# Two placed buffers, an in-place residual sum and an earlier transpose in a three-stage transformer block on one core

## The chip, the cores and the metric

The kernel runs on one core of a Trainium2 chip. The metric is the device time of one execution in microseconds (us). Three runs of the kernel before gave 2734.79, 2732.38 and 2726.05 us; their median is 2732.38.

## What is computed

The reference applies four residual blocks to 128 sequences of 64 tokens with 160 features (8192 tokens). Only the two in the middle matter closely here.

```python
x = x + ip_attention(x, ctx)                       # 20 heads of 8, keys and values from ctx
n = layer_norm(x, ln1); x = x + attention(n, n)    # 20 heads of 64 (self)
n = layer_norm(x, ln2); x = x + attention(n, ctx)  # 20 heads of 64 (cross)
x = x + geglu(layer_norm(x, ln3))                  # 640 hidden

def attention(x, ctx):
    q, k, v = x @ wq, ctx @ wk, ctx @ wv           # 160 (256) -> 1280 = 20 heads x 64
    attn = softmax(q @ k.T * 64**-0.5)             # 64 x 64 for each head of each sequence
    return (attn @ v) @ wo + bo
```

All in float32; the matrix products with 160 or 256 rows are made from a rounded high part and a rest.

## The kernel before, in words

**Stages and groups.** The tokens are cut into 16 groups of 512 (8 sequences). The ip attention runs over the 16 groups first, then `attention` (line 477) runs 32 group bodies: 16 of the self stage and 16 of the cross stage, in one pipeline; then `feed_forward` (line 872) runs 16. Each group's rows go out to HBM after a stage and are read again by the next one. In the trace the self stage lies between about 510 and 1500 us, the cross stage follows until about 2450 us, and the feed-forward part is the rest.

**A group body of the attention.** It has ten half steps `s` (0 to 9), two in each of five steps `x`. The 20 heads of a group are taken four at a time: five "quads" `w` = 0 to 4, and a quad (g, w) passes through a chain that spans three steps. In each half step TensorE (PE) projects 128 columns of queries, keys and values (lines 728, 748, 767), each into one PSUM bank, and ScalarE (ACT) copies each out (lines 616, 623, 631) before the next half step may write it. Besides that, for each quad:

- in step w+1, even half: PE makes the scores (`score`, line 771, 64 matrix products at line 783). VectorE (DVE) takes the maximum (`maximum`, line 236) and subtracts it (`shift`, line 243) into the tile `e[w % 3]`; ACT takes the exponential in place (line 264), last in its even half step, after the copies of queries, keys, outputs and values.
- in step w+1, odd half: DVE sums (line 253) and inverts (line 260); GpSimd (POOL) multiplies (`normalise`, line 269), which signals `normed`.
- in step w+2, even half: DVE transposes the 32 x 32 blocks (`square`, line 276, the instruction at 282) into another of the three `e` tiles (`squares(w)`). In DVE's hand-written order this comes after `maximum` and `shift` of the next quad.
- in step w+2, SyncE (SP): `place` (line 285) issues eight DMAs of 64 KB (line 295) that put the blocks where the whole transposed matrix needs them, in the one tile `placed`. It waits for the transpose and for `valued` of the quad before, because that quad's products read the same tile.
- in step w+3, even half: PE multiplies the placed squares with the values (`times_values`, line 789, 64 products at line 802), and signals `valued`. At s = 0 this stands ahead of the key projection, at s = 2, 4, 6, 8 behind it. Quad w = 2 thus has its products at step 0 of the next group body, w = 3 at step 1, w = 4 at step 2, w = 0 and 1 at steps 3 and 4 of their own.

`landed` counts 128 for each quad (8 DMAs of 16). Before, `shift` of a quad waits until the quad two before it has landed, and `square` until the quad before it has:

```python
        dve.wait_ge(self.normed, n + 1)
        if real(before(g, w, 1)[0]):
            dve.wait_ge(self.landed, PLACING * n)
```

**Steps of unequal length.** At s = 5, 6, 5 and 7 of the next group body PE makes the four output projections (`project_out`, line 807, ten products each at line 814), and DVE adds each to the residual rows (`add`, line 467, the instruction at 474). Steps 2 and 3 are thus longer, steps 0 and 1 short.

**The rows.** `Norm` (from line 318) has a tile `x` for the normalised rows, `xr` for the rows to which the result is added, and `xo` for the sum. POOL adds the bias to `xr` (`residual`, line 461, the instruction at 464) at s = 2; DVE adds the projections to `xr` into `xo`; SP stores `xo` (`store`, line 386, the DMA at 388) and loads the next `xr` (`load_again`, line 379, the DMA at 384). All of SP's DMAs are in one order: at x = 0 `place`, then the load of `x` for the next group (line 377); at x = 3 `place`, then the store (which waits for the four sums), then `load_again`; at x = 1, 2, 4 `place` alone. In the ip attention SP's body (line 1111) is: load of context and `x` for the next group (lines 1106 and 1109), `store`, `load_again`. In the feed-forward part (line 907) it is: load of `x`, `store`, `load_again`.

## Time and profile before

| | before |
|---|---|
| median of three runs | 2732.38 us |
| the profiled execution, its own time | 2735.43 us |
| its span (first to last instruction) | 2733.5 us |
| mean granted share of TensorE's clock | 0.982 |
| busy share of the span: PE, PEld, DVE, ACT, POOL | 95%, 78%, 58%, 48%, 30% |
| instructions | 89300 |

Each number of an instruction row is the start (us from the start of the span) and the duration; in brackets stands how long the engine had been idle before it and what ended that. L802 is line 802 of the kernel, PEld is the loading of weights on TensorE, SPq the queue of DMA issues on SyncE, whose duration ends with the last issue and not with the landing. "PEclk" is the granted share of TensorE's clock: 1.00 is 2.4 GHz and 0.50 is 1.2 GHz.

### The profile page before, as it was taken

How to read it: one execution, taken by the hardware profiler on the slowest of the kernel's cores; microseconds unless marked ns; L12 is line 12 of the kernel's file. 1: busy time of each engine (PE TensorE's matmuls, PEld its weight loads, DVE VectorE, ACT ScalarE, POOL GpSimd, SP SyncE). 2: the span in 40 equal slices, each digit the busy share in tenths (PEclk: the TensorE clock that was granted, in tenths of full speed). 3: DMA queues.
4: the chain of work that ended last, by engine and by line, in shares of the span. 5: the costliest groups of instructions: out<-in, count | busy, mean ns of one | idle time of the engine just before them, and what ended most of it. 6: DMA issues, size and time to landing. Idle time of an engine off the chain costs nothing. (4 is left out here: it accounts for less than half of the span.)

```text
span 2733.5 us, 89300 instructions
## 1 busy us (share of the span) xinstructions
PE 2584.9 (95%) x37888; PEld 2140.2 (78%) x37888; DVE 1584.7 (58%) x2449; ACT 1313.7 (48%) x2318; POOL 824.5 (30%) x584
## 2 busy tenths in 40 slices
PE   7989999899999999999999999999999999979999
PEld 5667777677787777877777888888888888867887
DVE  6887878665555555455556555454555555535554
ACT  6666666454445454445544444444444444422222
POOL 3433344323223222222222222223222222214443
PEclk9999999999999999999999999999999999989999
DMA  2222121332222222222233222222222222212221
GB/s 72 72 69 67 46 69 39 89 85 66 64 58 70 64 68 64 57 64 70 72 79 104 65 68 65 62 65 77 64 69 62 71 76 68 59 45 64 58 58 53
DMA packets 194350, 181.84 MB, mean 67 GB/s; under 512 B 25568, under 2 KB 153056, under 8 KB 194016
## 3 DMA queue, kind: packets, MB, share of 16 engines
q1 hardware_dynamic: 185376, 166.94, 23.6%
q10 hardware_dynamic: 8640, 9.70, 1.3%
q8 instruction: 300, 4.92, 0.8%
q14 instruction: 34, 0.28, 0.0%
HBM read 71.69 MB, written 20.97 MB: 34 GB/s over the span
## 5 line engine op out<-in xcount | busy, mean ns | idle before, releaser
L269 POOL TENSOR_TENSOR att_sm_e<-att_sm_e,att_sm_inverse 128x1024 f32<-128x1024 f32 x160 | 305.6, 1910 | 1406.9 <-DVE att_sm_inverse L260 1406.9
L623 ACT ACTIVATE att_keys<-att_sm_proj 128x512 f32<-128x512 f32 x320 | 191.8, 599 | 526.3 <-PE att_sm_proj L748 526.3
L814 PEld LDWEIGHTS att_sm_y<-att_wo,att_outs 128*128 128x128 f32 x2560 | 362.7, 191 | 19.8 <-issue 9.3
L814 PE MATMUL att_sm_y<-att_wo,att_outs 128*128 128x160 f32 x2560 | 371.9, 301 | 5.5 <-DVE ln_xo L474 4.8
L236 DVE TENSOR_REDUCE att_sm_top<-att_sm_scores 128x16 f32<-128x1024 f32 x160 | 195.6, 1222 | 248.5 <-PE att_sm_scores L783 248.0
L253 DVE TENSOR_REDUCE att_sm_total<-att_sm_e 128x16 f32<-128x1024 f32 x160 | 195.0, 1219 | 241.0 <-ACT att_sm_e L264 240.9
L631 ACT ACTIVATE att_values<-att_sm_proj 128x512 f32<-128x512 f32 x320 | 192.7, 602 | 223.3 <-PE att_sm_proj L767 222.6
L802 PEld LDWEIGHTS att_sm_out<-att_sm_placed,att_values 64*64 64x64 f32 x10240 | 169.2, 138 | 131.1 <-DMA att_sm_placed<-att_sm_e 89.2
L802 PE MATMUL att_sm_out<-att_sm_placed,att_values 64*64 64x64 f32 x10240 | 191.7, 225 | 72.4 <-DMA att_sm_placed<-att_sm_e 72.3
L644 ACT ACTIVATE att_outs<-att_sm_out 128x512 f32<-128x512 f32 x320 | 177.2, 597 | 170.9 <-PE att_sm_out L802 121.8
L616 ACT ACTIVATE att_queries<-att_sm_proj 128x512 f32<-128x512 f32 x320 | 190.3, 595 | 94.8 <-PE att_sm_proj L728 94.7
L243 DVE TENSOR_TENSOR att_sm_e<-att_sm_scores,att_sm_top 128x1024 f32<-128x1024 f32 x160 | 195.9, 1225 | 51.9 <-DMA att_sm_placed<-att_sm_e 36.4
L783 PEld LDWEIGHTS att_sm_scores<-att_keys,att_queries 64*64 64x64 f32 x10240 | 163.9, 134 | 46.2 <-issue 46.1
L282 DVE STREAM_TRANSPOSE att_sm_e<-att_sm_e 128x1024 f32<-128x1024 f32 x160 | 197.5, 1234 | 4.4 <-DMA att_sm_placed<-att_sm_e 4.4
L474 DVE TENSOR_TENSOR ln_xo<-att_sm_y,ln_xr 128x160 f32<-128x160 f32 x128 | 41.1, 321 | 263.8 <-PE att_sm_y L814 263.8
L783 PE MATMUL att_sm_scores<-att_keys,att_queries 64*64 64x64 f32 x10240 | 185.8, 221 | 0.0
L264 ACT ACTIVATE att_sm_e<-att_sm_e 128x1024 f32<-128x1024 f32 x160 | 168.6, 1054 | 0.0
L950 ACT ACTIVATE ff_gate<-ff_gate_p,ff_b_sb 128x512 f32<-128x512 f32 x80 | 55.0, 688 | 176.4 <-PE ff_gate_p L1010 176.4
L1325 DVE TENSOR_REDUCE ip_top<-ip_scores 128x16 f32<-128x1024 f32 x80 | 97.7, 1222 | 53.3 <-PE ip_scores L1478 52.6
L1249 ACT ACTIVATE ip_probT<-ip_turned 128x512 f32<-128x512 f32 x160 | 96.0, 600 | 66.5 <-PE ip_turned L1490 66.4
L767 PE MATMUL att_sm_proj<-cross_w_hi,att_c_hi 128*128 128x512 f32 (+1 forms) x384 | 114.5, 379 | 0.0
L748 PE MATMUL att_sm_proj<-att_c_hi,cross_w_hi 128*128 128x512 f32 x320 | 112.5, 433 | 0.0
(175 smaller groups left out, 5536.3 us busy)
## 6 DMA issues: line engine op xcount, KB each, us to landing
att_sm_placed<-att_sm_e SPq DMA_DIRECT2D x1280, 64.0 KB, 2.0
x<-ln_xo SPq DMA_DIRECT2D x48, 320.0 KB, 2.7
ln_x<-x SPq DMA_DIRECT2D x48, 320.0 KB, 3.4
ln_xr<-x SPq DMA_DIRECT2D x48, 320.0 KB, 3.3
ip_c_x<-in_ctx SPq DMA_DIRECT2D x16, 512.0 KB, 5.0
att_c_x<-in_ctx SPq DMA_DIRECT2D x16, 512.0 KB, 5.2
ip_x<-in_x SPq DMA_DIRECT2D x16, 320.0 KB, 5.6
ln_xr<-in_x SPq DMA_DIRECT2D x16, 320.0 KB, 3.7
```

The source lines that it names most:

```text
L236: dve.tensor_reduce(self.top[:], self.scored_keys(), axis=AX.X, op=ALU.max).then_inc(self.topped, 1)
L243: dve.tensor_tensor(self.e[w % 3][:].rearrange("p r q j -> p (r q) j"), self.scores[:].rearrange("p r (q j) -> p (r q) j", j=64), self.top ...
L253: dve.tensor_reduce(self.total[:], self.e[w % 3][:], axis=AX.X, op=ALU.add).then_inc(self.summed, 1)
L269: pool.tensor_tensor(e, e, self.inverse[:].rearrange("p r q -> p (r q)").unsqueeze(2).broadcast_to([P, 16, 64]), ALU.mult).then_inc(self.n ...
L282: dve.transpose(self.squares(w).rearrange("p h n i -> p n h i"), self.e[w % 3][:].rearrange("p r q (h j) -> p (r q) h j", h=2)).then_inc(s ...
L616: act.activation(queries[s % RING][:], sm.proj[0][:], ACT.Copy).then_inc(q_in, 1)
L623: act.activation(keys[s % RING][:], sm.proj[1][:], ACT.Copy).then_inc(k_in, 1)
L631: act.activation(values[:, t0:t0 + len(pieces), c0:c0 + n], sm.proj[2][:].rearrange("p (t c) -> p t c", c=n), ACT.Copy).then_inc(v_in, 1)
L644: act.activation(outs[:, 2 * w + z, :].rearrange("p (k b i) -> p k b i", k=4, b=2), sm.out[:, :, z * 256:(z + 1) * 256].rearrange("p b (k ...
L783: end = pe.matmul(sm.scores[b * 64:(b + 1) * 64, r, place], queries[(2 * w + c) % RING][rows, tokens], keys[(2 * w + c) % RING][rows, tokens],
L802: end = pe.matmul(sm.out[c * 64:(c + 1) * 64, b, col:col + 64], values[rows, 2 * z + t, head * 64:(head + 1) * 64], sm.placed[rows, :, 8 * ...
L814: end = pe.matmul(sm.y[:, 0:DIM], outs[:, 2 * w + z, block], wo_sb[:, u, :], start=u == 0, stop=u == UNITS - 1)
```

## The change

- There are two tiles `placed0` and `placed1`, used by even and by odd w, and a semaphore `landed` for each. `placings(g, w)` is the count of landings on one of them: three quads of a group use the even one, two the odd one.
- `place` waits for the `valued` of the quad that used the same tile before: (g, w-2) for w of 2 and more, (g-1, 4) for w = 0 and (g-1, 3) for w = 1.
- `square` waits for a landing only at w = 0 and 4, where the `e` tile that it writes was the source of the placing just before; at w = 1, 2, 3 it waits for the transpose before it.
- In DVE's order of the even half step, `square` of the quad two back stands ahead of `maximum` and `shift`.
- The tile `xo` is gone: the sum is written over `xr`, and `xr` is stored. `load_again` waits until that store has landed; in the attention it is issued at x = 4, behind that step's `place`, instead of at x = 3. In the ip attention and the feed-forward part it keeps its place in SP's order. The sum no longer waits for a store.

```diff
--- before.py
+++ after.py
@@ -215,7 +215,7 @@
         self.total = sb("total", [P, 2, 8])
         self.inverse = sb("inverse", [P, 2, 8])
         self.e = [sb(f"e{i}", [P, 2, 8, 64]) for i in range(3)]
-        self.placed = sb("placed", [P, 2, 16, 32])
+        self.placed = [sb(f"placed{i}", [P, 2, 16, 32]) for i in range(2)]
         self.scored = sem("scored")
         self.topped = sem("topped")
         self.shifted = sem("shifted")
@@ -224,7 +224,7 @@
         self.inverted = sem("inverted")
         self.normed = sem("normed")
         self.squared = sem("squared")
-        self.landed = sem("landed")
+        self.landed = [sem(f"landed{i}") for i in range(2)]
         self.valued = sem("valued")
 
     def scored_keys(self):
@@ -239,7 +239,7 @@
         g2, w2 = before(g, w, 2)
         dve.wait_ge(self.topped, g * QUADS + w + 1)
         if real(g2):
-            dve.wait_ge(self.landed, PLACING * (g2 * QUADS + w2 + 1))
+            dve.wait_ge(self.landed[w2 % 2], self.placings(g2, w2))
         dve.tensor_tensor(self.e[w % 3][:].rearrange("p r q j -> p (r q) j"),
                           self.scores[:].rearrange("p r (q j) -> p (r q) j", j=64),
                           self.top[:].rearrange("p r q -> p (r q)").unsqueeze(2).broadcast_to([P, 16, 64]),
@@ -273,27 +273,35 @@
 
         return self.e[(2, 0, 1, 2, 2)[w]][:].rearrange("p r q j -> p (r q j)").rearrange("p (h n i) -> p h n i", h=2, i=32)
 
+    def placings(self, g, w):
+
+        return PLACING * ((3 - w % 2) * g + w // 2 + 1)
+
     def square(self, dve, g, w):
 
         n = g * QUADS + w
         dve.wait_ge(self.normed, n + 1)
-        if real(before(g, w, 1)[0]):
-            dve.wait_ge(self.landed, PLACING * n)
+        g1, w1 = before(g, w, 1)
+        if w in (0, 4) and real(g1):
+            dve.wait_ge(self.landed[w1 % 2], self.placings(g1, w1))
+        elif w in (1, 2, 3):
+            dve.wait_ge(self.squared, n)
         dve.transpose(self.squares(w).rearrange("p h n i -> p n h i"),
                       self.e[w % 3][:].rearrange("p r q (h j) -> p (r q) h j", h=2)).then_inc(self.squared, 1)
 
     def place(self, sp, g, w):
 
         n = g * QUADS + w
+        g0, w0 = (g, w - 2) if w >= 2 else (g - 1, 4 - w)
         sp.wait_ge(self.squared, n + 1)
-        if real(before(g, w, 1)[0]):
-            sp.wait_ge(self.valued, n)
+        if real(g0):
+            sp.wait_ge(self.valued, g0 * QUADS + w0 + 1)
         for b in range(2):
             for i in range(2):
                 for j in range(2):
                     to, here = 64 * b + 32 * j, 64 * b + 32 * i
-                    sp.dma_start(self.placed[to:to + 32, i, :, :], self.squares(w)[here:here + 32, j, :, :])\
-                      .then_inc(self.landed, 16)
+                    sp.dma_start(self.placed[w % 2][to:to + 32, i, :, :], self.squares(w)[here:here + 32, j, :, :])\
+                      .then_inc(self.landed[w % 2], 16)
 
 
 def over_stages(engine, body):
@@ -324,7 +332,6 @@
 
         self.x = sb("x", [P, TILES, DIM])
         self.xr = sb("xr", [P, TILES, DIM])
-        self.xo = sb("xo", [P, TILES, DIM])
         self.n = sb("n", [P, TILES, 2 * P])
         self.stats = sb("stats", [P, TILES, 6])
         self.mv = sb("mv", [P, TILES, 2])
@@ -377,15 +384,13 @@
         sp.dma_start(self.x[:], x_in[n]).then_inc(self.arrived, 16)
 
     def load_again(self, sp, x_in, g, n=None):
-        if self.normed >= 0:
-            sp.wait_ge(self.stored, 16 * (g + self.normed + 1))
         if real(g + self.done - 1):
-            sp.wait_ge(self.added, TILES * (g + self.done))
+            sp.wait_ge(self.stored, 16 * (g + self.done))
         sp.dma_start(self.xr[:], x_in[g if n is None else n]).then_inc(self.again, 16)
 
     def store(self, sp, x_out, g, n=None):
         sp.wait_ge(self.added, TILES * (g + self.done + 1))
-        sp.dma_start(x_out[g if n is None else n], self.xo[:]).then_inc(self.stored, 16)
+        sp.dma_start(x_out[g if n is None else n], self.xr[:]).then_inc(self.stored, 16)
 
     def statistics(self, dve, g, t):
         g = g + self.normed
@@ -469,9 +474,7 @@
         dve.wait_ge(self.multiplied, TILES * g + t + 1)
         if t == 0:
             dve.wait_ge(self.resid, g + 1)
-            if real(g - 1):
-                dve.wait_ge(self.stored, 16 * g)
-        dve.tensor_tensor(self.xo[:, t, :], bank[:, 0:DIM], self.xr[:, t, :], ALU.add).then_inc(self.added, 1)
+        dve.tensor_tensor(self.xr[:, t, :], bank[:, 0:DIM], self.xr[:, t, :], ALU.add).then_inc(self.added, 1)
 
 
 def attention(nc, loads, ln, self_ctx, ff_ctx, self_w, cross_w, ff_matrices, x1, x2, x3, ctx_dram, identity, wos, bos, early,
@@ -576,12 +579,11 @@
                         sp.wait_ge(v_in, GROUPS * UNITS)
                         sp.wait_ge(ln.ready, 2 * GROUPS)
                         loads.plain_loads(sp, plain_late)
-                    if x == 3:
-                        if tail:
-                            done = stage if m != 0 else stage - 1
-                            ln.store(sp, x_of[done + 1], g - 1, g - 1 - done * GROUPS)
-                        if front:
-                            ln.load_again(sp, x_of[stage], g, n)
+                    if x == 3 and tail:
+                        done = stage if m != 0 else stage - 1
+                        ln.store(sp, x_of[done + 1], g - 1, g - 1 - done * GROUPS)
+                    if x == 4 and front:
+                        ln.load_again(sp, x_of[stage], g, n)
 
             for g in range(last + 1):
                 body(g, min(g // GROUPS, 1), g - min(g // GROUPS, 1) * GROUPS, g < last, g > 0)
@@ -691,11 +693,11 @@
                             dve.wait_ge(c_rounded, 2 * (g - GROUPS) + c + 1)
                             dve.tensor_tensor(c_lo[:, c, :], c_bank[c], c_hi[:, c, :].bitcast(F32),
                                               ALU.subtract).then_inc(c_split, 1)
+                    if not late and two:
+                        sm.square(dve, *before(g, x, 2))
                     if not late and one:
                         sm.maximum(dve, *before(g, x, 1))
                         sm.shift(dve, *before(g, x, 1))
-                    if not late and two:
-                        sm.square(dve, *before(g, x, 2))
                     if late and one:
                         sm.add_up(dve, *before(g, x, 1))
                         sm.invert(dve, *before(g, x, 1))
@@ -787,7 +789,7 @@
                 end.then_inc(sm.scored, 1)
 
             def times_values(g, w):
-                pe.wait_ge(sm.landed, PLACING * (g * QUADS + w + 1))
+                pe.wait_ge(sm.landed[w % 2], sm.placings(g, w))
                 pe.wait_ge(v_in, g * UNITS + v_needed[w])
                 if g * QUADS + w > 0:
                     pe.wait_ge(o_in, 2 * (g * QUADS + w))
@@ -801,7 +803,7 @@
                                 rows = slice(b * 64, (b + 1) * 64)
                                 end = pe.matmul(sm.out[c * 64:(c + 1) * 64, b, col:col + 64],
                                                  values[rows, 2 * z + t, head * 64:(head + 1) * 64],
-                                                 sm.placed[rows, :, 8 * r + 4 * c + 2 * z + t, :], start=True, stop=True)
+                                                 sm.placed[w % 2][rows, :, 8 * r + 4 * c + 2 * z + t, :], start=True, stop=True)
                 end.then_inc(sm.valued, 1)
 
             def project_out(g, t):
@@ -1365,9 +1367,7 @@
                 dve.wait_ge(ln.multiplied, TILES * g + t // 2 * 2 + 2)
                 if t == 0:
                     dve.wait_ge(ln.resid, g + 1)
-                    if real(g - 1):
-                        dve.wait_ge(ln.stored, 16 * g)
-                dve.tensor_tensor(ln.xo[:, t, :], y[:, t % 2 * DIM:(t % 2 + 1) * DIM], ln.xr[:, t, :], ALU.add)\
+                dve.tensor_tensor(ln.xr[:, t, :], y[:, t % 2 * DIM:(t % 2 + 1) * DIM], ln.xr[:, t, :], ALU.add)\
                    .then_inc(ln.added, 1)
 
             def body(g, front, tail, ahead):
```

## Rows read from the trace of the kernel before

**Rows 1.** By stretch: us, busy of PE, PEld, DVE, ACT, POOL, PEclk, DMA share, GB/s.

```profile
510.00:1510.00 1000.00, 933.28 (x14668) 775.75 (x14659) 570.72 (x858) 493.89 (x843) 281.67 (x190) 0.98 0.28 71
1560.00:2400.00 840.00, 839.94 (x12109) 708.90 (x12108) 436.93 (x663) 393.10 (x655) 216.88 (x148) 1.00 0.27 67
```

**Rows 2.** PE's waits from 510 to 1510, then from 2400 to 2470: us, times, longest.

```profile
PE att_sm_out L802 <- DMA att_sm_placed<-att_sm_e: 56.8, 36, 2.5
...
PE att_sm_out L802 <- DMA att_sm_placed<-att_sm_e: 15.5, 3, 8.0
```

**Rows 3.** In time order, PE, self stage, just after a wait at L802.

```profile
1009.85 0.63 PE L748 MATMUL att_sm_proj<-ln_hi,self_w_lo 128*128 128x512 f32 x1
```

**Rows 4.** Quad (12, 2) in time order: POOL, DVE, and PE's products.

```profile
1226.25 1.90 POOL L269 TENSOR_TENSOR att_sm_e<-att_sm_e,att_sm_inverse 128x1024 f32<-128x1024 f32 x1 [14.38 <-DVE att_sm_inverse L260]
...
1233.14 1.23 DVE L282 STREAM_TRANSPOSE att_sm_e<-att_sm_e 128x1024 f32<-128x1024 f32 x1
...
1240.80 1.16 PE L802 MATMUL att_sm_out<-att_sm_placed,att_values 64*64 64x64 f32 x64 [0.90 <-DMA att_sm_placed<-att_sm_e]
```

**Rows 5.** Quad (12, 4), from its exponential to its products, with what runs beside.

```profile
1245.04 1.08 ACT L264 ACTIVATE att_sm_e<-att_sm_e 128x1024 f32<-128x1024 f32 x1
...
1247.74 1.90 POOL L269 TENSOR_TENSOR att_sm_e<-att_sm_e,att_sm_inverse 128x1024 f32<-128x1024 f32 x1 [8.68 <-DVE att_sm_inverse L260]
...
1249.60 1.55 POOL L464 TENSOR_TENSOR ln_xr<-ln_xr,ln_bias 128x640 f32<-128x640 f32 x1
...
1249.03 1.22 DVE L236 TENSOR_REDUCE att_sm_top<-att_sm_scores 128x16 f32<-128x1024 f32 x1 [1.37 <-PE att_sm_scores L783]
...
1250.49 1.22 DVE L243 TENSOR_TENSOR att_sm_e<-att_sm_scores,att_sm_top 128x1024 f32<-128x1024 f32 x1 [0.24 <-DVE att_sm_top L236]
...
1251.63 1.23 DVE L282 STREAM_TRANSPOSE att_sm_e<-att_sm_e 128x1024 f32<-128x1024 f32 x1
...
1252.85 1.05 ACT L264 ACTIVATE att_sm_e<-att_sm_e 128x1024 f32<-128x1024 f32 x1
...
1252.89 5.91 SPq L295 DMA_DIRECT2D att_sm_placed<-att_sm_e  x8
...
1253.80 0.59 ACT L616 ACTIVATE att_queries<-att_sm_proj 128x512 f32<-128x512 f32 x1
...
1254.94 0.39 PE L728 MATMUL att_sm_proj<-ln_hi,self_w_hi 128*128 128x512 f32 x1
...
1260.28 1.16 PE L802 MATMUL att_sm_out<-att_sm_placed,att_values 64*64 64x64 f32 x64 [2.02 <-DMA att_sm_placed<-att_sm_e]
```

**Rows 6.** DVE beside POOL in time order: a transpose, then two rows normalised.

```profile
538.52 1.23 DVE L282 STREAM_TRANSPOSE att_sm_e<-att_sm_e 128x1024 f32<-128x1024 f32 x1
...
538.94 1.30 POOL L434 TENSOR_TENSOR ln_n<-ln_x,ln_shift 128x512 f32<-128x512 f32 x1
...
1446.46 2.25 DVE L417 TENSOR_SCALAR ln_x<-ln_x,ln_mv,ln_rstd 128x160 f32<-128x160 f32 x2
...
1446.44 1.90 POOL L269 TENSOR_TENSOR att_sm_e<-att_sm_e,att_sm_inverse 128x1024 f32<-128x1024 f32 x1 [8.79 <-DVE att_sm_inverse L260]
```

**Rows 7.** Step 1 of a body in the cross stage: POOL, DVE, ACT.

```profile
1682.35 1.91 POOL L269 TENSOR_TENSOR att_sm_e<-att_sm_e,att_sm_inverse 128x1024 f32<-128x1024 f32 x1 [9.97 <-DVE att_sm_inverse L260]
...
1686.23 1.23 DVE L243 TENSOR_TENSOR att_sm_e<-att_sm_scores,att_sm_top 128x1024 f32<-128x1024 f32 x1
...
1689.62 1.05 ACT L264 ACTIVATE att_sm_e<-att_sm_e 128x1024 f32<-128x1024 f32 x1
```

**Rows 8.** The ip attention: issue to landing (page's sixth part), an issue, its reader.

```profile
x<-ln_xo SPq DMA_DIRECT2D x48, 320.0 KB, 2.7
...
ip_x<-in_x SPq DMA_DIRECT2D x16, 320.0 KB, 5.6
...
263.79 0.80 SPq L1109 DMA_DIRECT2D ip_x<-in_x  x1
...
272.92 0.67 ACT L1195 ACTIVATE ip_xn<-ip_x 128x512 f32<-128x512 f32 x1
```

## The prediction

> **What bounds the kernel now.** First the table of busy shares in the section on the profile: PE is busy 95% of the span and no other engine over 60%, so a gain must come from PE's idle time or from its clock. An average over the span hides where that is, so the view by stretch comes next [rows 1]. The cross stage (1560 to 2400) has PE busy 839.94 of 840 us at a granted clock of 1.00, the 2.4 GHz level: nothing is to be had there. The self stage (510 to 1510) has PE busy 933.28 of 1000 us and a clock of 0.98. Third, PE's waits by releaser: 56.8 us in 36 waits of the self stage end with a landing in `placed`, and 15.5 us in three waits at the end of the cross stage [rows 2]. The clock belongs to the same waits: after one the same form of product takes 0.63 us [rows 3] that takes about 0.39 at full clock [rows 5], the ratio of the 1.2 GHz level to 2.4 GHz; the cross stage, without waits, stays at 1.00. A clock of 0.98 over 1000 us is 2% of PE's work lost, 20 us (15 to 25 by the rounding).
>
> The last view is the order in time around such a wait. Two quads of each group body wait, w = 2 and w = 4: their products fall in steps 0 and 2, on either side of the short step 1. For quad (12, 2) POOL's multiplication ends at 1226.25 + 1.90 = 1228.15, yet the transpose starts only at 1233.14, behind `maximum` and `shift` of the next quad, which wait for the next scores; the products start at 1240.80 after 0.90 us of idle PE [rows 4]. For quad (12, 4) the multiplication ends at 1249.64, DVE takes the maximum and the subtraction first (1249.03 and 1250.49), the transpose starts at 1251.63, the eight DMAs at 1252.89, and the products at 1260.28 after 2.02 us [rows 5]. From first DMA to products it is 7.39 us.
>
> **The change, part by part.**
>
> *The transpose at the head.* At w = 2 it can start at 1228.2 instead of 1233.14, 4.9 us earlier. With one tile the placing would still be held by the products of the quad before, in the same step; with two tiles it waits only for those of w = 0, a step further back. SP's own queue holds a store in front, whose sums are done about when the multiplication is. The wait here was 0.90 us, up to 2.5 elsewhere [rows 2], and 4.9 covers all of them: these waits go entirely.
>
> At w = 4 the transpose starts at 1249.7 instead of 1251.63, and the DMAs at 1250.95. With the same 7.39 us they have landed at 1258.34, while PE would be free at 1260.28 - 2.02 = 1258.26 [rows 5]. So 0.1 us is left. That the wait at w = 2 is gone doesn't alter it, since the exponential at 1245.04 stands in ACT's queue behind copies of what PE makes after the products at 1240.80, and moves with them.
>
> *What is queued behind the transpose now.* Maximum and subtraction of the next quad. At step 1 they would start at 1250.9 instead of 1249.03, so the subtraction ends near 1250.9 + 1.22 + 0.24 + 1.22 = 1253.6 and the exponential starts there instead of at 1252.85, 0.8 us late. Behind it on ACT is the copy of queries, 1253.80 moved to about 1254.6 and done at 1255.2; PE's next query projection needs it and stood at 1254.94 [rows 5]. PE loses about 0.35 us there. The two small losses partly cover each other (a late PE waits less for the landing); I take 0.45 us for each body, 16 bodies, **7 us**. In the cross stage the multiplication ends at 1684.26; transpose (1.23), maximum (1.22) and the 0.24 between put the subtraction at about 1687.0, to end at 1688.2, and ACT takes the exponential only at 1689.62 [rows 5, 7]: 1.4 us of cover, cost nothing. If the transpose waited over 1.4 us longer, PE would feel it.
>
> *The waits for landings.* At w = 4 and 0 the transpose still waits for the placing before it. That of w = 3 is finished a step earlier. That of w = 4 lands about when PE starts its products, and the multiplication of the next w = 0 ends there too; what stands behind in step 2 is followed by the long step with two output projections, which covers it.
>
> *Two tiles, two semaphores.* The number of DMAs, their sizes and the products are the same: nothing.
>
> *Sums in place.* The same 128 additions, one operand in PSUM, one in SBUF: nothing. The store is read from `xr`, so the next load of `xr` waits for the store to land, 2.7 us after its issue [rows 8]. In the attention it is issued behind a placing of some 5.9 us [rows 5], so the store has landed, and it has more than a step until the bias is added (1249.60 [rows 5]); moved past the placing, it holds no placing up. In the ip attention the loads of context and rows are queued behind that wait. If nothing hid it, it would cost 16 x 2.7 = 43 us; at best nothing. The load of `x` goes out at 263.79, takes 5.6 us to land, 269.4, and its reader on ACT starts at 272.92 [rows 8]: 3.5 us of room for a delay of 2.7. I take 1 us, for a slow store here and there. In the feed-forward part SP has the same wait; there it is bounded by 43 us and 0 too, and I take 0, since the bias is added behind three larger operations of POOL.
>
> *The end of the cross stage.* Nothing covers the chain there. Of its 15.5 us [rows 2] between none and some 6 can go; I take 3, the transpose being 1.9 earlier [rows 5] for each of the last quads, and the placing no longer held by the products before.
>
> *A rule against it.* A transpose that starts as the multiplication ends runs beside POOL's next operation (1249.60 for 1.55 us [rows 5]). The trace has a transpose of 1.23 us that ran while POOL worked from 538.94, no longer than others [rows 6]; two row normalisations beside a POOL multiplication took 2.25 us together, almost all of it the multiplication's 1.90 [rows 6]. So some operations of DVE are held by POOL, and the transpose is not. The Trainium skill (SBUF — State Buffer, section "SBUF: two separate sides") says that DVE in a two-port mode and GpSimd take one port pair for a whole instruction, and the loser is blocked. By that rule, were the transpose one of those, the time would be the rival's below; the rows speak against it.
>
> **Sum.** Waits 56.8 + clock 20 + end 3 = 79.8 away; 7 + 1 = 8 added: 72 us. The profiled execution took 2735.43 us, so 2663.6; the median of the runs is 3 us below that execution, so **2661 us**.
>
> **The rivals.**
> - *Partly: the wait at w = 4 stays.* If the transpose is held by POOL's 1.55 us [rows 5], or landing takes longer, about 1.6 us of wait remain in each of 16 bodies, 26 us, and about a third of the clock's 20 with it, 7. Gain 39: 2693 us. For it: the margin at w = 4 is nil by my own working. Against: the unblocked transpose in rows 6.
> - *Nothing moves.* Some other wait, in SP's queue or for `valued`, holds the placing until it starts as late as now: 2732 us. Against it: at 1250.95 the products of two quads back are long done.
> - *Slower: the transpose holds DVE.* The mechanism is the wait of `square` with maximum, subtraction, exponential and the query copies behind it. It decides from 1.4 us of delay in the cross stage [rows 7], where PE has no slack at all [rows 1]. If multiplication or landing came so late that 0.8 us beyond this cover reached PE in each of 160 even steps, that is 128 us on top of 2661: 2789. Half of that, 64 us, would end at 2725, level with now. Against it: the multiplications end before or with the next scores in the rows looked at.
>
> **How the numbers follow.** The forecast has 0.68, the partial rival 0.22, nothing moved 0.04, slower 0.06. The first two are faster, so faster 0.90, same 0.04, slower 0.06, where 0.3% (8 us) is about what a measurement of this kernel can tell from no change. The range: 88 us at best (clock 25, end 6, no losses) gives 2645, and a spread between runs of some 4 us puts the low end at 2640; the partial rival and as much spread give 2700.
>
> **What would show it.** Right: no wait at w = 2, waits at L802 in the self stage down from 56.8 to under 10 us, its clock at 1.00, bodies there shorter by about 4 us; the cross stage unchanged at PE 840 of 840; the transpose right behind POOL's multiplication. Partly right: waits of 1 to 2 us at w = 4, transposes longer than 1.3 us beside POOL. Wrong: new waits of PE for ACT's copies of queries or keys in the cross stage, or the ip attention longer with ACT waiting for `ip_x`.

## The result and the profile after

The changed kernel took 2665.06 us (median of four runs, 2662.80 to 2667.56) against 2730.63 us (four runs, 2726.05 to 2734.79): a ratio of 0.9757, 95% interval 0.9739 to 0.9776. It is faster by 65.6 us. The profiled execution took 2663.56 us with a span of 2661.6 us, 71.9 us shorter than the span before, where the sum of the prediction had 72. That agreement is in part luck, as the stages show, and in part the choice of executions: the profiled one before lies 4.8 us above its median (2735.43 against 2730.63), the one after 1.5 us below. By the medians the gain is 6 us under the sum.

First the page of the changed kernel, the busy shares. PE's busy time fell by 18.4 us (2584.9 before) with the same number of instructions, which points to a higher clock.

```profile
PE 2566.5 (96%) x37888; PEld 2125.8 (80%) x37888; DVE 1606.2 (60%) x2449; ACT 1316.5 (49%) x2318; POOL 826.6 (31%) x584
```

Then the time by stage, taken from the start of the first score product of bodies 0, 16 and 31 in each profiled execution (the self stage is thus bodies 0 to 15). The names of the experiments are explained below.

| kernel | ip | self | bodies 16 to 30 | rest | span |
|---|---|---|---|---|---|
| before | 509.1 | 916.7 | 947.5 | 360.2 | 2733.5 |
| after | 504.5 | 857.2 | 943.8 | 356.2 | 2661.6 |
| e1, order alone | 510.1 | 866.2 | 943.7 | 360.0 | 2680.1 |
| e2, all but the order | 509.4 | 922.2 | 947.8 | 357.8 | 2737.2 |
| e3, sum in place alone | 510.0 | 909.3 | 946.3 | 358.5 | 2724.2 |
| e4, head but for w = 4 | 509.6 | 885.8 | 945.8 | 357.7 | 2698.8 |
| e5, all but the second tile | 502.3 | 864.3 | 944.0 | 358.0 | 2668.5 |
| e6, reload at step 3 | 503.3 | 857.4 | 943.8 | 357.0 | 2661.6 |
| e7, head but for w = 2 | 503.5 | 879.4 | 943.9 | 355.9 | 2682.7 |
| e8, head 1.2 us later | 503.8 | 900.0 | 945.5 | 360.4 | 2709.7 |
| e9, old order once | 503.1 | 855.3 | 943.7 | 356.3 | 2658.4 |
| e10, after once more | 507.8 | 857.9 | 944.0 | 355.1 | 2664.9 |

Of the 71.9 us, 59.5 came out of the self stage. Inside it the bodies differ. Bodies 2 to 14 went from 748.3 to 691.1 us, 57.6 to 53.2 us each; body 15 lost 5.1; bodies 16 and 17, into which the waits of before reached, lost 3.6 together; bodies 0 and 1 got 2.7 us longer. The stretches of bodies 2 to 14, first before, then after (columns as in [rows 1]):

```profile
614.00:1362.00 748.00, 702.62 (x11128) 586.43 (x11126) 404.42 (x612) 364.64 (x613) 210.98 (x143) 0.98 0.27 65
```

```profile
612.00:1303.00 691.00, 688.21 (x11129) 574.89 (x11128) 418.36 (x612) 365.84 (x613) 211.58 (x143) 1.00 0.29 70
```

PE's idle time fell from 748.00 - 702.62 = 45.4 to 2.8 us, and its busy time by 14.4 us for the same products: waits 42.6 and clock 14.4, together the 57. Beside them stands the cross stage after, for [rows 1], with PE as full as it was:

```profile
1490.00:2330.00 840.00, 840.00 (x12164) 708.67 (x12163) 438.31 (x663) 393.05 (x656) 219.54 (x149) 1.00 0.27 67
```

PE's waits over the first 16 bodies after (us in total, times, longest), for [rows 2], and then those at the end of the cross stage. The stretch of [rows 2] is a little longer; over the same 16 bodies the landing's waits before were 54.8 us in 35.

```profile
PE att_sm_proj L730 <- ACT att_queries L618: 5.5, 5, 2.5
PE att_sm_proj L730 <- DVE ln_lo L460: 3.5, 2, 3.2
...
PE att_sm_out L804 <- DMA att_sm_placed<-att_sm_e: 0.5, 1, 0.5
```

```profile
PE att_sm_out L804 <- DMA att_sm_placed<-att_sm_e: 13.3, 2, 7.1
```

The wait for a landing is down from 56.8 us in 36 waits to 0.5 us in one. In its place stands a wait for the copies of queries, and nearly all of it lies in bodies 0 and 1: 4.6 us there by the waits of that stretch alone, against 1.1 us before. The same two quads as in [rows 4, 5], after, in order of time for each quad:

```profile
1175.92 1.91 POOL L269 TENSOR_TENSOR att_sm_e<-att_sm_e,att_sm_inverse 128x1024 f32<-128x1024 f32 x1 [13.59 <-DVE att_sm_inverse L260]
...
1177.86 1.25 DVE L289 STREAM_TRANSPOSE att_sm_e<-att_sm_e 128x1024 f32<-128x1024 f32 x1 [1.14 <-POOL att_sm_e L269]
1179.14 5.33 SPq L303 DMA_DIRECT2D att_sm_placed<-att_sm_e  x8
1189.49 0.69 PE L804 MATMUL att_sm_out<-att_sm_placed,att_values 64*64 64x64 f32 x32
...
1196.44 1.90 POOL L269 TENSOR_TENSOR att_sm_e<-att_sm_e,att_sm_inverse 128x1024 f32<-128x1024 f32 x1 [7.71 <-DVE att_sm_inverse L260]
1198.30 1.56 POOL L469 TENSOR_TENSOR ln_xr<-ln_xr,ln_bias 128x640 f32<-128x640 f32 x1
1198.49 1.25 DVE L289 STREAM_TRANSPOSE att_sm_e<-att_sm_e 128x1024 f32<-128x1024 f32 x1 [2.13 <-POOL att_sm_e L269]
1199.66 1.18 DVE L236 TENSOR_REDUCE att_sm_top<-att_sm_scores 128x16 f32<-128x1024 f32 x1
1199.76 4.94 SPq L303 DMA_DIRECT2D att_sm_placed<-att_sm_e  x8
1200.88 1.23 DVE L243 TENSOR_TENSOR att_sm_e<-att_sm_scores,att_sm_top 128x1024 f32<-128x1024 f32 x1
1202.14 1.06 ACT L264 ACTIVATE att_sm_e<-att_sm_e 128x1024 f32<-128x1024 f32 x1 [0.48 <-DVE att_sm_e L243]
1203.10 0.58 ACT L618 ACTIVATE att_queries<-att_sm_proj 128x512 f32<-128x512 f32 x1
1203.73 0.51 PE L730 MATMUL att_sm_proj<-ln_hi,self_w_hi 128*128 128x512 f32 x1
1207.10 1.16 PE L804 MATMUL att_sm_out<-att_sm_placed,att_values 64*64 64x64 f32 x64
```

Both transposes now follow POOL's multiplication within 0.15 us of its end (1175.92 + 1.91 = 1177.83, and 1196.44 + 1.90 = 1198.34), and neither product waits. At w = 2 there are 10.35 us from the first DMA to the products, far more than a landing needs. At w = 4 there are 7.34 us, where 7.39 had ended a wait before; but the eight DMAs were issued in 4.94 us instead of 5.91, and by the semaphore events of the trace the last of them had landed at 1206.14, 0.97 us ahead of the products. Before, it landed at 1260.24, 0.04 us ahead of them.

### The profile page after: what moved, and what is told of

The parts are those of the page before. It is cut to its first block and busy times, and to the rows that moved or that the text cites. A ratio compares the mean times of both kernels' runs of the same rounds, so it can differ in the third digit from the quotient of the medians.

```text
span 2661.6 us, 89216 instructions
## 1 busy us (share of the span) xinstructions
PE 2566.5 (96%) x37888; PEld 2125.8 (80%) x37888; DVE 1606.2 (60%) x2449; ACT 1316.5 (49%) x2318; POOL 826.6 (31%) x584
## 5 line engine op out<-in xcount | busy, mean ns | idle before, releaser
L477 DVE TENSOR_TENSOR ln_xr<-att_sm_y,ln_xr 128x160 f32<-128x160 f32 x128 | 41.2, 322 | 235.8 <-PE att_sm_y L816 235.3
L1490 PE MATMUL ip_turned<-identity_sb,ip_e 128*128 128x128 f32 x640 | 100.2, 279 | 13.9 <-ACT ip_probT L1251 11.4
```

## The experiments

**e1: the order on DVE alone.** The kernel before, with only the transpose put ahead of the maximum and the subtraction.

```diff
+                    if not late and two:
+                        sm.square(dve, *before(g, x, 2))
                     if not late and one:
                         sm.maximum(dve, *before(g, x, 1))
                         sm.shift(dve, *before(g, x, 1))
-                    if not late and two:
-                        sm.square(dve, *before(g, x, 2))
```

> The kernel before with one edit: the transpose at the head of the even step; one placed tile, all its waits for landings, the separate sum tile kept. Theory (the place in DVE's order is what counts, the second tile adds little): the placing is then held by the products of the quad before, which end at 1232.8 for quad (12, 2) and 1251.2 for quad (12, 4), 1.6 and 1.7 us earlier than the placings started. PE's waits for the placed tile in the self stage fall from 56.8 to 10 to 15 us, the clock there returns to 0.99 or more, time 2670 to 2685 us. Rival (the second tile is needed): the waits stay above 35 us, time 2700 us or more.

Measured: 2682.24 us against 2734.48 (ratio 0.9803, 0.9775 to 0.9832). PE's waits over the first 16 bodies:

```profile
PE att_sm_out L802 <- DMA att_sm_placed<-att_sm_e: 9.4, 13, 1.2
PE att_sm_proj L728 <- ACT att_queries L616: 5.6, 5, 2.5
```

So the order alone brings 52 us, where the whole change brings 66. With one tile there are still short waits for the landing, and none of them is over 1.2 us. Of the wait for queries 4.6 us lie in bodies 0 and 1, as in the changed kernel (1.6 in e2, which has the old order), so it belongs to the order and not to the tiles.

**e2: all of the change but the order.** The changed kernel with that block put back behind the subtraction.

```diff
-                    if not late and two:
-                        sm.square(dve, *before(g, x, 2))
                     if not late and one:
                         sm.maximum(dve, *before(g, x, 1))
                         sm.shift(dve, *before(g, x, 1))
+                    if not late and two:
+                        sm.square(dve, *before(g, x, 2))
```

> The changed kernel with the transpose put back behind maximum and subtraction; two tiles, two semaphores and the sum in place kept. Theory: the placings start when they did before, since the transpose was last and not the products of the quad before; waits for the placed tile in the self stage 50 to 60 us, time 2722 to 2735 us. Rival (the tile was the limit): waits under 25 us, time under 2700 us.

Measured: 2721.14 us (ratio 0.9951, 0.9927 to 0.9974), a microsecond under the range, and the landing's waits about as long as ever (54.8 before):

```profile
PE att_sm_out L804 <- DMA att_sm_placed<-att_sm_e: 53.3, 33, 2.7
```

The rival, by which the tiles and not the order are the lever, falls. The profiled execution was the slowest of its eight runs (2739.15), so the stage table shows this kernel slower than its median.

**e3: the sum in place alone.** The kernel before with one tile fewer for the rows, and the reload at step 4.

```diff
         if real(g + self.done - 1):
-            sp.wait_ge(self.added, TILES * (g + self.done))
+            sp.wait_ge(self.stored, 16 * (g + self.done))
...
-        sp.dma_start(x_out[g if n is None else n], self.xo[:]).then_inc(self.stored, 16)
+        sp.dma_start(x_out[g if n is None else n], self.xr[:]).then_inc(self.stored, 16)
...
-            if real(g - 1):
-                dve.wait_ge(self.stored, 16 * g)
-        dve.tensor_tensor(self.xo[:, t, :], bank[:, 0:DIM], self.xr[:, t, :], ALU.add).then_inc(self.added, 1)
+        dve.tensor_tensor(self.xr[:, t, :], bank[:, 0:DIM], self.xr[:, t, :], ALU.add).then_inc(self.added, 1)
```

> The kernel before with the sum written over the residual rows and the reload behind the store alone. Theory: the wait for the store is hidden in all three parts, 2726 to 2734 us, ip attention and feed-forward within 3 us of before. Rival (the queue behind the wait pays): the ip attention is longer by up to 16 x 2.7 = 43 us, time 2745 to 2775 us. Second rival (the in-place form itself gives the 4 to 5 us by which the ip attention was shorter after the change): 2722 to 2726 us, with the ip attention shorter by 4 to 5 us.

Measured: 2720.36 us (ratio 0.9946, 0.9921 to 0.9970), some 6 us under the range that I had given. The ip attention took 510.0 us, as in e1 (510.1), which has the tile `xo` and ran on the same chip; so the price of 43 us is excluded and so is a gain there. About 2 us lie in the rest. The other gain of this execution lies in the self stage (909.3 against 916.7), with the landing's waits no shorter:

```profile
PE att_sm_out L796 <- DMA att_sm_placed<-att_sm_e: 54.9, 35, 2.6
```

What is left is a higher clock in that stage (0.99): it fell to the 1.2 GHz level 5 times there, against 12 in the execution before. Kernel e2 has the same sums, 922.2 us there and 12 falls again. Yet both kernels with the old order and the sum in place have medians 13 to 14 us under the kernel before, with intervals that exclude 1, while with the new order the sum in place shows nothing (e1 0.9803 without it, e5 below 0.9802 with it). What it does in the old order was not tried and is open.

**e4 and e7: the old place for one quad of five.** The changed kernel, with the transpose of w = 4 (e4) or of w = 2 (e7) behind the subtraction. The edit of e4; in e7 the 4 is a 2:

```diff
-                    if not late and two:
+                    if not late and two and before(g, x, 2)[1] != 4:
                         sm.square(dve, *before(g, x, 2))
...
                         sm.shift(dve, *before(g, x, 1))
+                    if not late and two and before(g, x, 2)[1] == 4:
+                        sm.square(dve, *before(g, x, 2))
```

> The changed kernel, but the transpose of quad w = 4 alone goes back behind maximum and subtraction. Theory (the two waits of a body are separate, each worth its own idle time and clock): the wait of about 2 us at w = 4 returns in each body of the self stage, 16 x 2 = 32 us and some clock, none at w = 2; time 2692 to 2710 us. Rival (one delay that is passed on from w = 2 to w = 4, so that taking either away is enough): under 2675 us.

> The changed kernel, but the transpose of quad w = 2 alone goes back behind maximum and subtraction. Theory: the waits of 0.9 to 2.5 us at w = 2 return in each body of the self stage, 20 to 28 us, none at w = 4, and some clock; time 2685 to 2702 us. Rival (passed on from one to the other): under 2675 us.

Measured: e4 2700.20 us (ratio 0.9860, 0.9824 to 0.9896), e7 2686.83 us (0.9850, 0.9823 to 0.9878; the two ran beside different runs of the kernel before, 2734.48 and 2729.96 us). PE's waits, e4 and then e7:

```profile
PE att_sm_out L806 <- DMA att_sm_placed<-att_sm_e: 28.9, 15, 2.7
```

```profile
PE att_sm_out L806 <- DMA att_sm_placed<-att_sm_e: 22.0, 18, 2.1
```

The two waits are separate: 28.9 + 22.0 = 50.9 us, about what the whole had been, and the self stage is 28.6 and 22.2 us longer than in the changed kernel, 50.8 together. By the waits the larger one is that at w = 4, the very one of which I had doubted that it would go. The whole times don't tell the two apart: the medians lie 35.1 and 21.8 us over the changed kernel's 2665.06, but the ratios to the kernel before on the same chip are 0.9860 and 0.9850 (changed kernel 0.9757).

**e5: all but the second tile.** The waits for landings and for `valued` are those of before too.

```diff
-        self.placed = [sb(f"placed{i}", [P, 2, 16, 32]) for i in range(2)]
+        self.placed = sb("placed", [P, 2, 16, 32])
...
-        self.landed = [sem(f"landed{i}") for i in range(2)]
+        self.landed = sem("landed")
```

> The changed kernel with one placed tile and the waits for landings of before; transpose at the head and the sum in place kept. Theory (the second tile is worth the 9.4 us of waits that were left with one, the sum in place 2 to 4 us outside the self stage): self stage 863 to 869 us, waits for the placed tile there 7 to 12 us, time 2674 to 2682 us. Rival (the sum in place gives the 14 us that it showed alone, through the clock, and the tile nothing): 2663 to 2670 us.

Measured: 2673.07 us (ratio 0.9802, 0.9770 to 0.9834), a microsecond under the range. Waits as in e1:

```profile
PE att_sm_out L796 <- DMA att_sm_placed<-att_sm_e: 8.4, 15, 1.4
```

The self stage took 864.3 us (e1 866.2) against 857.2 with both tiles. The second tile is worth 7 to 9 us, and only with the new order: e2, which has it, is no faster than e3, which hasn't.

**e6: the reload back at step 3**, right behind the store whose landing it waits for.

```diff
-                    if x == 3 and tail:
...
-                    if x == 4 and front:
-                        ln.load_again(sp, x_of[stage], g, n)
+                    if x == 3:
...
+                        if front:
+                            ln.load_again(sp, x_of[stage], g, n)
```

> The changed kernel with the reload of the residual rows put back to step 3, ahead of the placing of w = 2. Theory: the store goes out at 1176.75 and lands at 1179.15, the placing of (12, 2) went out at 1179.14 and would start at 1179.8; its landing has some 3 us to spare, so nothing: 2662 to 2669 us. Rival (the reload beside the placing, or the queue behind the wait, pays): 1 to 2 us in each of 32 bodies of which the self stage's 16 show, 2680 to 2700 us.

Measured: 2663.38 us (0.9758, 0.9730 to 0.9786) and the same stages: where the reload stands costs nothing.

**e8: the transpose 1.2 us later.** An extra maximum of DVE over the tile, into a tile that nobody reads, ahead of each transpose. It measures how much cover the new order has.

```diff
+        dve.tensor_reduce(self.spare[:], self.e[w % 3][:].rearrange("p r q j -> p (r q j)"), axis=AX.X, op=ALU.max)
         dve.transpose(self.squares(w).rearrange("p h n i -> p n h i"),
```

> The changed kernel with one more operation of DVE of some 1.2 us (a maximum over the multiplied tile, whose result nobody reads) ahead of each transpose, which makes the transpose and all that is behind it that much later. Theory (my margins: w = 4 lands with nearly nothing to spare in the self stage, exponential and query copy of step 1 have none either, the cross stage has 1.1 to 1.6 us): 1.0 to 1.8 us in each body of the self stage, 16 to 29 us, and up to 10 us of clock, cross stage longer by 0 to 3 us; time 2683 to 2705 us. Rival A (there is more room than worked out): 2663 to 2672 us. Rival B (the slower case: DVE's order holds ACT and PE in the cross stage too): cross stage longer by 20 us or more, time over 2715 us.

Measured: 2712.15 us (0.9932, 0.9911 to 0.9952), 7 us above the range. DVE's busy time rose by 182.5 us, so the operation took 1.14 us. The cross stage (bodies 16 to 30) lost 1.7 us in all, so the cover that I had put at 1.4 us holds against 1.14. The self stage lost 42.8. PE's waits in bodies 2 to 14:

```profile
PE att_sm_proj L732 <- ACT att_queries L620: 16.8, 25, 1.1
PE att_sm_y L818 <- DVE ln_xr L479: 9.8, 13, 0.9
PE att_sm_out L806 <- DMA att_sm_placed<-att_sm_e: 1.5, 3, 0.9
```

And ACT's, in e8 and in the changed kernel:

```profile
ACT att_sm_e L265 <- DVE att_sm_e L244: 45.9, 37, 1.8
```

```profile
ACT att_sm_e L264 <- DVE att_sm_e L243: 11.3, 23, 0.7
```

The prediction named the landing at w = 4 as the one without margin, and put 0.35 us on the copy of queries. The landing isn't the first to give way: what stands next to the path is DVE's subtraction, the exponential and the copy of queries behind it on ACT, and DVE's sums of rows. The landing comes later by the same amount as PE does, so its wait hardly grows: in bodies 2 to 14 it was done 0.8 us ahead of the products on average, in e8 as in the changed kernel.

**e9 and e10: the old order once, and the changed kernel again.** In e9, step 2 of body 0 alone has the transpose behind the subtraction; e10 is the changed kernel without any edit, on the same chip.

```diff
-                    if not late and two:
+                    once = stage == 0 and m == 0 and x == 2
+                    if not late and two and not once:
                         sm.square(dve, *before(g, x, 2))
...
                         sm.shift(dve, *before(g, x, 1))
+                    if not late and two and once:
+                        sm.square(dve, *before(g, x, 2))
```

> The changed kernel, but in one step alone, step 2 of the first body, the transpose goes back behind maximum and subtraction. Theory (the self stage's first two bodies became 2.7 us longer because there the transpose waits 1.25 us for POOL in front of the maximum, the exponential is late, ACT's weight load with it, the query copy behind that, and PE stands idle for 2.50 us and then runs at the 1.2 GHz level): this idle time is under 1 us, the first two bodies 100 to 105 us instead of 107.5, total 2 to 7 us under the changed kernel of the same call, some 2658 to 2663 us. Rival (something else sets the start of the stage, the weight load itself): the first two bodies stay within 1.5 us of 107.5.

> The changed kernel as it is, for comparison with the run before it on the same chip: 2660 to 2668 us; first two bodies of the self stage 106 to 109 us with an idle time of PE near 2.5 us at its 16th microsecond; ip attention 500 to 512 us, which also shows how much of the 4.6 us by which it was shorter was chance.

Measured: e9 2663.03 us (0.9755, 0.9729 to 0.9781), e10 2665.45 us (0.9757, 0.9730 to 0.9783). Bodies 0 and 1 took 105.7 us in e9 and 108.4 in e10. Their waits for queries, in e9 also for landings, and granted clock, e9 and then e10:

```profile
PE att_sm_proj L733 <- ACT att_queries L618: 3.0, 3, 1.8
PE att_sm_out L807 <- DMA att_sm_placed<-att_sm_e: 1.8, 2, 1.5
...
503.00:609.00 106.00, 95.63 (x1521) 76.83 (x1524) 76.35 (x108) 59.00 (x107) 30.89 (x21) 0.98 0.33 85
```

```profile
PE att_sm_proj L730 <- ACT att_queries L618: 4.7, 2, 2.8
...
507.00:616.00 109.00, 98.45 (x1508) 78.79 (x1507) 76.23 (x108) 59.59 (x107) 30.57 (x20) 0.95 0.32 83
```

The one wait that the edit aimed at, 2.81 us in e10, is 1.00 in e9, so the order at that step makes it. But a wait of 1.47 us for a landing comes in its place: PE's idle time in the two bodies is the same (10.4 us in e9, 10.5 in e10), and what e9 gains is a clock that fell less. The bodies missed the range of 100 to 105 by a little, and so did the total, whose gain of 2.4 us is within the intervals: e9 can't be called faster than the changed kernel.

## Why the prediction was right, and where its sum was not

Forecast 2661, measured 2665.06, and the first case came about. Term by term, as spans of the two profiled executions:

| where | forecast | measured |
|---|---|---|
| bodies 0 and 1 | -6.0 (their share of the 56.8) | +2.7 |
| bodies 2 to 17 | -(50.8 + 20) + 7 = -63.8 | -57.2 - 5.1 - 3.6 = -65.9 |
| end of the cross stage, feed-forward | -3 | -4.0 |
| ip attention | +1 | -4.6 |
| sum | -71.8 | -71.8 |

*The two waits and the clock: right.* The waits at w = 2 and w = 4 went for the reason given, the place of the transpose on DVE (e1, e2), each by itself (e4, e7), and with them the lower clock (PE's busy time fell by 18.9 us in bodies 2 to 17, 14.4 of them in bodies 2 to 14, where I had 20). One reading in the prediction doesn't come out: 0.63 over 0.39 us is 1.6 and not the 2 between the levels. The granted clock at that row (1009.80 to 1012.00) is 0.50 all the same, and the products start 0.43 us apart there, against 0.23 to 0.24 at 1.00; so the durations of neighbours overlap.

*The cost of 7 us behind the transpose: too large.* I had the exponential 0.8 us late and PE 0.35; in the body shown ACT waits 0.48 us for the subtraction, and the query projection does not wait at all, it only takes 0.51 instead of 0.39 us. Over bodies 2 to 14 PE waited 0.2 us for queries and 0.5 for a landing. In bodies 2 to 17 the landing's waits fell by 50.3 us and PE's idle time by 47.0, so everything else cost 3.3 us where I had 7. The margin at w = 4, which I took as nil from one landing of 7.39 us, was larger: in these bodies the eight DMAs landed 6.33 to 8.06 us after the first issue (mean 6.71; before 6.33 to 7.81, mean 7.23), between 0.04 and 1.96 us ahead of the products, 0.8 on average. Why they landed sooner is not shown.

*Bodies 0 and 1: the step of the sum that failed.* I counted all waits for landings as gone, those of the first two bodies among them, and looked at the queue behind the transpose in a body of the steady state alone. At the start it is different:

```profile
512.90 1.25 DVE L289 STREAM_TRANSPOSE att_sm_e<-att_sm_e 128x1024 f32<-128x1024 f32 x1 [1.25 <-POOL att_sm_e L269]
514.07 1.19 DVE L236 TENSOR_REDUCE att_sm_top<-att_sm_scores 128x16 f32<-128x1024 f32 x1
515.29 1.22 DVE L243 TENSOR_TENSOR att_sm_e<-att_sm_scores,att_sm_top 128x1024 f32<-128x1024 f32 x1
516.55 1.06 ACT L264 ACTIVATE att_sm_e<-att_sm_e 128x1024 f32<-128x1024 f32 x1 [1.35 <-DVE att_sm_e L243]
518.85 0.47 ACT L161 ACTIVATE cross_w_hi<-cross_stage 128x320 fp32r<-128x320 f32 x1 [1.25 <-DMA cross_stage<-in_a_wq]
519.23 0.58 ACT L618 ACTIVATE att_queries<-att_sm_proj 128x512 f32<-128x512 f32 x1
519.86 0.69 PE L730 MATMUL att_sm_proj<-ln_hi,self_w_hi 128*128 128x512 f32 x1 [2.50 <-ACT att_queries L618]
```

DVE idles 1.25 us for POOL with the next maximum in its queue, and the exponential is 1.35 us late. ACT also loads and rounds weights there: it waits 1.25 us for a load that it issued with the exponential (1.12 us before) and comes to the queries with PE idle for 2.50 us, against 0.91 before. This is the slower rival's mechanism in small, at the one place where the cover is gone. The two bodies, first before, then after:

```profile
509.00:614.00 105.00, 93.48 (x1513) 75.59 (x1516) 76.22 (x108) 58.61 (x106) 30.73 (x21) 1.00 0.32 85
```

```profile
504.00:612.00 108.00, 98.31 (x1511) 78.82 (x1509) 76.32 (x108) 59.21 (x107) 30.69 (x21) 0.95 0.32 84
```

From first score to first score, and beside the kernels with the old order:

| bodies 0 and 1 | us | PE busy | PE idle |
|---|---|---|---|
| before | 104.8 | 93.2 | 11.5 |
| e2, old order | 107.2 | 96.1 | 11.1 |
| e3, old order | 108.6 | 96.2 | 12.4 |
| after | 107.5 | 97.8 | 9.7 |
| e10, after once more | 108.4 | 97.9 | 10.5 |

So the 6.0 us of landing waits did go, but new waits took most of their place, and PE's idle time fell by 1.8 us alone. The rest of the +2.7 is the lower clock, 4.6 us of busy time. This part of it is not the order's alone: the clock fell in e2 and e3 too, and there the two bodies are as long as after the change. Against the one execution before, the term is 8.7 us on the wrong side; against e2 and e3 it is some 6 us, a gain that didn't come. The smaller cost elsewhere gives 2 back.

*The ip attention: right in kind, and hidden by chance.* The sum in place costs nothing there that shows. The -4.6 us are no gain of the change: with this same code the ip attention took between 502.3 and 510.0 us in ten profiled kernels, 509.4 to 510.0 in the three on the chip of e1 (510.1 without it), 502.3 to 503.8 in the four on another, and 503.1 and 507.8 on a third. In the two executions compared 4.0 of the 4.6 us are PE's busy time (458.0 and 454.0 us for the same products), which again points to the clock. With the 1 us that I had added, this makes 5.6 of the 8.7 us that the first bodies are off; the smaller cost and the end of the stage give the other 3.1. That is why the sum agrees better than its terms.

*End and feed-forward.* The waits at the end went from 15.5 to 13.3 us, 2.2 for my 3. Another 1.8 us came out of the feed-forward part, where I had put 0. From its first product to the end it took 268.3 us before and 268.8 in e1, and 265.8 to 267.9 in the ten kernels with the sum in place. Why was not tried.

*The rule against it: it does not reach this operation.* All transposes of the changed kernel, 94 of which ran beside an operation of POOL for over 0.2 us (durations in ns, least, median, most):

```profile
L289 DVE STREAM_TRANSPOSE att_sm_e<-att_sm_e x160: 1231/1245/1247, 512.9 to 2365.1; 128x1024 f32<-128x1024 f32 x160
```

None took over 1.25 us. The Trainium skill (SBUF — State Buffer, section "SBUF: two separate sides") has the loser of the port pair blocked for a whole instruction where DVE is in a two-port mode or has two inputs in SBUF; for this transpose no run here shows a block. The partial rival and the slower one needed it, a longer landing or a later multiplication, and none came.

## What to carry to other kernels

Where a product waits for a chain over several engines, look first at how the links stand in each engine's own order: a link that is ready but queued behind work that waits for something later can hold up the product, and a second buffer alone then brings nothing (e2 against e3), while it adds to a better order (e5 against the change). Before counting what is queued behind the moved link as covered, look at the first and last passes of a loop too, not only at a middle one. And compare forecast and result by stage, and by medians beside the profiled executions, since errors of opposite sign can make a sum come out.

## What was not expected of the hardware

The lower clock does not follow from the length of a wait alone. In bodies 2 to 14 before, 10 of the 14 landing waits of 1.8 us and more were followed by products at the 1.2 GHz level, and the longest of them was not. None of the 14 shorter ones was. That is one execution and no limit: in e2 waits of 1.62 and 1.65 us were followed by the lower level, and in e3, with 29 such waits, only four were, after 1.75, 1.78, 2.08 and 2.39 us. Two of the long ones before, with the products after them:

```profile
665.03 1.99 PE L802 MATMUL att_sm_out<-att_sm_placed,att_values 64*64 64x64 f32 x64 [1.83 <-DMA att_sm_placed<-att_sm_e]
666.94 0.79 PE L748 MATMUL att_sm_proj<-ln_hi,self_w_hi 128*128 128x512 f32 x1
667.53 0.63 PE L748 MATMUL att_sm_proj<-ln_hi,self_w_lo 128*128 128x512 f32 x1
...
686.41 1.16 PE L802 MATMUL att_sm_out<-att_sm_placed,att_values 64*64 64x64 f32 x64 [2.47 <-DMA att_sm_placed<-att_sm_e]
688.53 0.39 PE L728 MATMUL att_sm_proj<-ln_hi,self_w_hi 128*128 128x512 f32 x1
```

After 1.83 us of idle PE the products take 0.63 us, after 2.47 us 0.39. A kernel with such waits also spreads more from run to run: the kernel before from 2722 to 2744 us over its runs here, e2 from 2714 to 2739, the changed kernel and e10 from 2662 to 2668. But e5, with 8.4 us of such waits left, has 2669 to 2681 too. Whether the number of times that the clock falls makes this spread was not shown.
